# Value products of a differential attention: the exponents as the stationary side, 64 value columns streaming

## The chip, the cores and the metric

The kernel runs on 8 cores of one Trainium2 chip, a batch element on each core, with no exchange between them. The metric is the device time in microseconds of the slowest core. Engines are named as in the profile: PE is TensorE (PEld its weight loads), DVE VectorE, ACT ScalarE, POOL GpSimd, SP SyncE, which issues all DMAs.

## The reference

One pre-norm decoder layer for each of 8 batch elements of 1024 rows by 512: `x` goes through a differential self-attention, a cross-attention with a feed-forward part against `ctx_1024`, and an int8 product, each added to its input. The change is in the first of the three:

```python
q = (x @ Wq.T).reshape(B, T, 2 * H, hd)     # H = 8 heads, two maps each, hd = 32
k = (x @ Wk.T).reshape(B, T, 2 * H, hd)
v = (x @ Wv.T).reshape(B, T, H, 2 * hd)     # 64 value columns a head
...
scores = jnp.where(causal[None, None], scores, -jnp.inf)
attn = jax.nn.softmax(scores.astype(jnp.float32), axis=-1)
attn = attn.reshape(B, H, 2, T, T)
attn = attn[:, :, 0] - lam * attn[:, :, 1]
out = jnp.einsum('bhqk,bhkd->bhqd', attn, v)
out = layernorm(out) * (1.0 - LAMBDA_INIT)
```

## The kernel before

The layer is written out by hand for each engine, with semaphores. Three parts follow one another and overlap at their borders. First the projections of all eight row tiles, up to about 90 us. Then the attention, in `ATTEND_SLOTS` = 96 slots. In its second half, and after it, each of the eight row tiles goes through the output projection, the cross-attention, the feed-forward part and the int8 product; the table `WHEN` gives, for each tile and step, the slot in which PE does it, and the other engines follow one to five slots later. Every engine walks the same slots in the same order, so an instruction's place in its engine's queue is fixed, and only its semaphores move it in time.

The attention works on pairs `p` = 0 to 15: half `c = p // 8` of the queries (512 of them) and head `h = p % 8`. A slot is one key tile `j` of 128 keys of one pair: four slots a pair in the first half, eight in the second. For both maps `m` of the head a slot holds:

- PE, `score` (L645): keys by queries into a PSUM bank, 128 keys on the partitions, up to 512 queries in the columns, in f16. The last four key tiles of a pair lie on the diagonal; there only the columns from `span(p, j)` on are computed, 512, 384, 256 and 128 of them, and a 128x128 product adds the mask (L647).
- ACT, `exp` (L883): the exponentials, from PSUM to `prob`, in f32, `RING` = 3 slots deep. The second map's turn waits for the first's.
- PE, `multiply` (L663): one or two slots later (`VALUE_LAGS` = (2, 1), by half), values by exponentials in f32. The 64 value columns of the head are the stationary side, and the exponentials stream. Map 0 goes to the PSUM partitions 0 to 63 and map 1 to 64 to 127, so each half of the array works for one map. The last value column is all ones, so row 63 collects the sums of the softmax.

```python
last = pe.matmul(o_ps(p)[m * VD:(m + 1) * VD, q0:CHUNK], v_all[:, j, h * VD:(h + 1) * VD],
                 probs_of(p, j, m), start=(j == 0), stop=(j == key_tiles(p) - 1))
```

So a pair ends with its output turned, 128 rows (two maps of 64) by 512 queries, in one bank, and `HEAD_LAGS` says how many slots behind the pair's last key tile each closing step comes. ACT copies the bank to `oT_sb` (`copy_out`, L889). PE turns it back in four blocks of 128 into the same bank (`turn_out`, L670): then the queries are on the partitions, and the bank's columns are ordered by block of queries, map and value column. DVE reads the bank (`combine`, L1133 to L1153): sums, reciprocal, ratio, map 0 less lambda times map 1, and the row sums that centre it. ACT squares (L895), DVE and POOL form the variance and its root (L1158, L1162, L1451), DVE scales (L1169). `multiply` of a later pair waits with `combined` for the bank (`o_ps`).

Other users of PE in the first half are the last turns of queries and keys (L598) and the turns of the context (L718). SP loads queries and keys for the pairs from a scratch in device memory (`load_qk`, L482, 8 DMAs a pair in the first half, 12 in the second) and the context tiles (L489), all in one queue.

Of the kernel before, what the change touches and what calls it, by code (L numbers as in the profile page):

```python
# [29 lines left out]
ACT = mybir.ActivationFunctionType  # L30
# [3 lines left out]
P = 128  # L34
# [6 lines left out]
VD = C // HEADS  # L41
CHUNKS = 2
CHUNK = T // CHUNKS
CT = CHUNK // P
# [14 lines left out]
PAIRS = CHUNKS * HEADS  # L59


COPY, TURN_OUT, SQUARE, VARIANCE, NORM_HEAD = range(5)


HEAD_LAGS = ((1, 2, 5, 6, 8), (1, 2, 3, 4, 5), (0, 1, 2, 2, 3))
VALUE_LAGS = (2, 1)


def key_tiles(p):

    return CT * (p // HEADS + 1)


def keys_before(p):

    return sum(key_tiles(i) for i in range(p))
# [58 lines left out]
def reached(eng, sem, value):  # L135

    if value > 0:
        eng.wait_ge(sem, value)
# [10 lines left out]
def spread(ap, shape):  # L149
    return ap.unsqueeze(2).broadcast_to(shape)  # L150
# [21 lines left out]
def decoder_layer(nc, x, context, wq_t, wk_t, wv_t, wproj_t, lq1, lk1, lq2, lk2, w1_t, b1, w2_t, b2, gamma, beta,  # L172
                  rhs_t, rope, out):
    with ExitStack() as ctx:
        def sb(name, shape, dt=F32):
            return ctx.enter_context(nc.sbuf_tensor(name, shape, dt))

        def sem(name):
            return nc.alloc_semaphore(name)

        def sems(names):
            return [sem(n) for n in names.split()]


        ident, ident16, mask16, ones = sb("ident", [P, P]), sb("ident16", [P, P], F16), sb("mask16", [P, P], F16), \
# [6 lines left out]
        v_all, o_all = sb("v_all", [P, TILES, C]), sb("o_all", [P, TILES, C])  # L192
# [10 lines left out]
        a = Arena(attend_sb)  # L203
        qk_sb = a.take([2 * 3 * 2 * CHUNK], F16)
        prob = a.take([RING, 2, CHUNK])
        oT_sb = a.take([CHUNK])
        minus = a.take([CT, VD])
        qk_more = a.take([2 * 3 * CHUNK], F16)
        sums, inv, ratio, head_eps = sb("sums", [P, CT, 2]), sb("inv", [P, CT]), sb("ratio", [P, CT]), sb("head_eps", [P, 2, CT])
# [22 lines left out]
        a = Arena(shared)  # L232
# [17 lines left out]
        a = Arena(shared)  # L250
# [4 lines left out]
        for i in range(SETS):  # L255
            if i == CT:
                a = Arena(attend_sb)
# [7 lines left out]
        a = Arena(shared)  # L265
# [49 lines left out]
        def o_ps(p):  # L315

            return bank[:, (6, 7, 1)[p % 3] if p < HEADS else 6 + p % 2]
# [14 lines left out]
        def prod_ps(t):  # L332
# [16 lines left out]
            "qkT_ready qkT_hi qkT_lo")  # L349
        ctx_turned, gain_chain = sems("ctx_turned gain_chain")  # L350
        qk_loaded = [sem(f"qk_loaded{i}") for i in range(5)]
        (scored, expd, multiplied, o_copied, o_turned, head_sums_ready, inv_ready, ratio_ready, minus_ready, combined,
         completed) = sems(
            "scored expd multiplied o_copied o_turned head_sums_ready inv_ready ratio_ready minus_ready combined completed")
        weight_centred = sem("weight_centred")
        c_loaded = [sem(f"c_loaded{i}") for i in range(2)]
        v_hi, v_lo, keys_turned, keys_copied = sems("v_hi v_lo keys_turned keys_copied")
# [45 lines left out]
        def unit(p, j, m):  # L403
            return 2 * (keys_before(p) + j) + m

        def span(p, j):

            return max(j * P - p // HEADS * CHUNK, 0)
# [4 lines left out]
        def probs_of(p, j, m):  # L413
            return prob[:, (keys_before(p) + j) % RING, m, 0:CHUNK - span(p, j)]

        def attend_at(n):

            for p in range(PAIRS):
                if n < keys_before(p + 1):
                    return p, n - keys_before(p)  # L420
            return PAIRS, n - ATTEND_SLOTS

        def ended(n, step):

            return [p for p in range(PAIRS) if keys_before(p + 1) + HEAD_LAGS[(p >= HEADS - 1) + (p >= HEADS)][step] == n]

# [125 lines left out]
        def _(pe):  # L552
# [97 lines left out]
            def multiply(p, j):  # L650
                h = p % HEADS
                pe.wait_ge(expd, unit(p, j, 1) + 1)
                if j == 0:
                    reached(pe, combined, p - 2 if p < HEADS else p - 1)
                    if p == 2:
                        pe.wait_ge(qkT_lo, 2 * TILES)
                    if p == 0:
                        pe.wait_ge(qkT_lo, 2 * ATTENDING)
                    if p == 1:
                        pe.wait_ge(gain_chain, 1)  # L660
                q0 = span(p, j)
                for m in range(2):
                    last = pe.matmul(o_ps(p)[m * VD:(m + 1) * VD, q0:CHUNK], v_all[:, j, h * VD:(h + 1) * VD],  # L663
                                     probs_of(p, j, m), start=(j == 0), stop=(j == key_tiles(p) - 1))
                last.then_inc(multiplied, 1)

            def turn_out(p):
                pe.wait_ge(o_copied, p + 1)
                for b in range(CT):
                    last = pe.transpose(o_ps(p)[:, b * P:(b + 1) * P], oT_sb[:, b * P:(b + 1) * P], ident[:, :])  # L670
                last.then_inc(o_turned, 1)

            def scores(n):
                p, j = attend_at(n)
# [4 lines left out]
            def values(n):  # L679

                for c, lag in enumerate(VALUE_LAGS):
                    p, j = attend_at(n - lag)
                    if n >= lag and p < PAIRS and p // HEADS == c:
                        multiply(p, j)
                for p in ended(n, TURN_OUT):
                    turn_out(p)

            def turn(t, lag, src, dt=F32):

# [142 lines left out]
        def _(act):  # L832
# [50 lines left out]
                    act.activation(probs_of(p, j, m), s_ps(n)[:, span(p, j):CHUNK], ACT.Exp, scale=MAP_SCALE  # L883
                                   ).then_inc(expd, 1)

            def copy_out(p):
                act.wait_ge(multiplied, keys_before(p + 1))
                reached(act, o_turned, p)
                act.activation(oT_sb, o_ps(p), ACT.Copy).then_inc(o_copied, 1)  # L889

            def square_heads(p):
                c, h = divmod(p, HEADS)
                act.wait_ge(completed, p + 1)
                reached(act, head_var_ready, 2 * p)
                act.activation(head_squares[:, :, :], o_all[:, c * CT:(c + 1) * CT, h * VD:(h + 1) * VD], ACT.Square  # L895
                               ).then_inc(squared, 1)

            def attend(n):

                for p in ended(n, COPY):  # L900
                    copy_out(p)
                for p in ended(n, SQUARE):
                    square_heads(p)

# [90 lines left out]
        def _(dve):  # L995
# [132 lines left out]
            def combine(p):  # L1128

                c, h = divmod(p, HEADS)  # L1130
                dve.wait_ge(o_turned, p + 1)
                src = o_ps(p).rearrange("p (b m d) -> p b m d", b=CT, m=2)
                dve.tensor_copy(sums[:, :, :], src[:, :, :, DIMS]).then_inc(head_sums_ready, 1)  # L1133
                dve.wait_ge(head_sums_ready, p + 1)
                if p == 0:
                    dve.wait_ge(lam_chain, 7)
                dve.reciprocal(inv[:, :], sums[:, :, 1]).then_inc(inv_ready, 1)
                reached(dve, head_var_ready, 2 * (p - 1))
                dve.scalar_tensor_tensor(head_eps[:, p % 2], sums[:, :, 0], HEAD_EPS, sums[:, :, 0], op0=ALU.mult, op1=ALU.mult
                                         ).then_inc(inv_ready, 1)  # L1140
                dve.wait_ge(inv_ready, 2 * p + 1)
                dve.scalar_tensor_tensor(ratio[:, :], sums[:, :, 0], lam[:, :], inv[:, :], op0=ALU.mult, op1=ALU.mult
                                         ).then_inc(ratio_ready, 1)
                dve.wait_ge(ratio_ready, p + 1)
                dve.tensor_tensor(minus[:, :, 0:DIMS], src[:, :, 1, 0:DIMS], spread(ratio[:, :], [P, CT, DIMS]), ALU.mult
                                  ).then_inc(minus_ready, 1)
                dve.wait_ge(minus_ready, p + 1)
                o_h = o_all[:, c * CT:(c + 1) * CT, h * VD:(h + 1) * VD]
                dve.tensor_tensor(o_h[:, :, 0:DIMS], src[:, :, 0, 0:DIMS], minus[:, :, 0:DIMS], ALU.subtract
                                  ).then_inc(combined, 1)  # L1150
                dve.wait_ge(combined, p + 1)

                dve.tensor_reduce(o_h[:, :, DIMS], o_h[:, :, 0:DIMS], AX, ALU.add, negate=True).then_inc(completed, 1)  # L1153

            def head_vars(p):

                dve.wait_ge(squared, p + 1)
                dve.tensor_reduce(head_sq[:, :], head_squares[:, :, :], AX, ALU.add).then_inc(head_var_ready, 1)  # L1158
                dve.wait_ge(head_var_ready, 2 * p + 1)
                dve.wait_ge(inv_ready, 2 * p + 2)  # L1160
                reached(dve, head_fac_ready, p)
                dve.scalar_tensor_tensor(head_var[:, :], head_sq[:, :], 1.0 / VD / (1.0 - LAMBDA_INIT) ** 2, head_eps[:, p % 2],  # L1162
                                         op0=ALU.mult, op1=ALU.add).then_inc(head_var_ready, 1)
# [5 lines left out]
                dve.tensor_tensor(o_h, o_h, spread(head_fac[:, :], [P, CT, VD]), ALU.mult).then_inc(heads_normed, 1)  # L1169

            def attend(n):
                for p in ended(n, TURN_OUT):
                    combine(p)
                for p in ended(n, VARIANCE):
                    head_vars(p)
                for p in ended(n, NORM_HEAD):
                    norm_heads(p)
# [111 lines left out]
            def slot(n):  # L1289
                if n >= ATTEND_SLOTS:  # L1290
                    attend(n)
# [285 lines left out]
```

## Time and profile before

| | us |
|---|---|
| median of 3 runs | 451.2 |
| lowest and highest run | 449.8, 451.83 |
| the profiled execution | 451.69 |
| its span, slowest core (core 3) | 449.9 |
| spans of the 8 cores | 446.8 to 449.9 |

Busy time is the time in which an engine has at least one instruction running, and a share is of the span. A PE record runs from the start of a matmul to a modelled end behind its last column, and the next matmul can start before that; how long one keeps the engine is read from the distance of two starts. `128*64` and `128*128` are the rows and columns of the array that an instruction uses, and `128x512 f32` is what streams. Each core's mean granted clock was 0.960 to 0.971 of 2.4 GHz.

### The profile page before, as it was taken

To read this page: it belongs to the slowest core of one execution; us is meant where nothing else is said; L and a number is where in the kernel's file an instruction comes from. 1 tells how busy PE (TensorE), PEld (TensorE's weight loads), DVE (VectorE), ACT (ScalarE), POOL (GpSimd) and SP (SyncE) were. 2 spreads that over 40 slices of the span, in tenths; PEclk is the share of its full clock that TensorE was granted. 3 is DMA by queue.
4 is the path that set the end of the run, shared out by engine and by line. 5 is a ranking of instruction groups with operands and counts; after the bars stand their busy time and mean duration, and the time that the engine had idled before them with its cause. 6 is when DMAs were issued, how large, how long until landed. Compare 5 with 4: busy or idle time off the path is not lost.

```text
span 449.9 us, 6311 instructions; the slowest of 8 cores (446.8 to 449.9 us)
## 1 busy us (share of the span) xinstructions
PE 403.3 (90%) x2177; PEld 186.8 (42%) x2177; DVE 300.2 (67%) x570; ACT 186.9 (42%) x368; POOL 141.8 (32%) x189
## 2 busy tenths in 40 slices
PE   0989999898999999999999999999969989999705
PEld 0444555453444334444444443433335434554302
DVE  3799998756767586765378287285846534675893
ACT  4352544467566555455235334345521222212232
POOL 3035775524434340320230141130324110230263
PEclk9999999989899999999999999999969989999956
DMA  7726734599754853231030030400111000000001
GB/s 216 227 77 169 160 117 98 92 176 198 184 145 86 174 141 70 95 88 31 0 72 0 2 75 20 80 16 0 46 53 44 1 0 1 1 0 1 0 23 70
DMA packets 33023, 34.29 MB, mean 76 GB/s; under 512 B 5344, under 2 KB 23776, under 8 KB 32992
## 3 DMA queue, kind: packets, MB, share of 16 engines
q1 hardware_dynamic: 32992, 33.90, 30.9%
q8 instruction: 17, 0.28, 0.3%
q14 instruction: 14, 0.11, 0.1%
HBM read 27.59 MB, written 6.29 MB: 75 GB/s over the span
## 4 chain that ended last, share of the span: by engine, by line
PE 70%; DVE 13%; ACT 6%; DMA 4%; issue 3%; SPq 1%; POOL 1%; POOLq 0%; ACTq 0%; DVEq 0%
PE bank L663 13%; PE bank L704 11%; PE bank L747 9%; PE bank L731 9%; PE bank L645 6%; PE bank L570 6%; PE bank L693 3%; DMA shared<-in_x 3%; PE bank L581 3%; ACT attend_sb L883 2%; PE bank L755 2%; PE bank L670 2%; PE bank L598 2%; DVE small L1201 1%; DMA shared<-in_ctx 1%
## 5 line engine op out<-in xcount | busy, mean ns | idle before, releaser
L883 ACT ACTIVATE attend_sb<-bank 128x512 f32<-128x512 f32 (+1 forms) x192 | 83.8, 493 | 106.7 <-PE bank L647 56.4
L663 PE MATMUL bank<-attend_sb,v_all 128*64 128x512 f32 (+3 forms) x384 | 84.5, 521 | 0.0
L645 PE MATMUL bank<-attend_sb 128*128 128x512 f16 (+1 forms) x192 | 52.3, 332 | 2.7 <-DVE shared L1076 1.0
L1461 POOL TENSOR_TENSOR small<-small,eps 128x1 f32<-128x1 f32 x32 | 7.6, 238 | 126.1 <-DVE small L1203 126.0
L570 PE MATMUL bank<-shared 128*128 128x512 f16 x192 | 43.8, 386 | 0.0
L1451 POOL TENSOR_TENSOR head_fac<-head_var,half 128x4 f32<-128x4 f32 x16 | 18.3, 1145 | 55.0 <-DVE head_var L1162 54.9
L645 PEld LDWEIGHTS bank<-attend_sb 128*128 128x128 f16 x192 | 17.9, 98 | 38.6 <-ACT attend_sb L883 24.6
L731 PE MATMUL bank<-shared 128*128 128x512 f16 x144 | 32.1, 379 | 0.2 <-DVE shared L1195 0.2
L747 PE MATMUL bank<-shared 128*128 128x512 f16 x144 | 32.1, 379 | 0.0
L663 PEld LDWEIGHTS bank<-attend_sb,v_all 128*64 128x64 f32 x384 | 19.2, 136 | 25.1 <-issue 20.7
L570 PEld LDWEIGHTS bank<-shared 128*128 128x128 f16 x192 | 19.2, 100 | 22.0 <-issue 1.6
L647 PE MATMUL bank<-mask,ident 128*128 128x128 f16 x128 | 25.8, 221 | 0.0
L693 PE MATMUL bank<-ident,shared 128*128 128x128 f32 (+1 forms) x96 | 13.7, 266 | 12.0 <-DVE shared L1281 9.7
L1439 POOL TENSOR_TENSOR shared<-shared 128x1024 f32<-128x1024 f32 x8 | 18.8, 2352 | 10.5 <-DVE shared L1076 10.5
L581 PE MATMUL bank<-shared 128*128 128x512 f16 x96 | 21.9, 379 | 0.2 <-DVE shared L999 0.2
L1195 DVE TENSOR_TENSOR shared<-bank,shared 128x512 f16<-128x512 f32 x18 | 12.3, 683 | 13.8 <-ACT shared L907 13.7
L747 PEld LDWEIGHTS bank<-shared 128*128 128x128 f16 x144 | 13.8, 98 | 18.4 <-issue 2.6
L1446 POOL TENSOR_TENSOR shared<-shared 128x1024 f32<-128x1024 f32 x8 | 18.9, 2358 | 6.7 <-DVE shared L1088 6.7
L731 PEld LDWEIGHTS bank<-shared 128*128 128x128 f16 x144 | 13.8, 98 | 17.2 <-issue 1.4
L907 ACT ACTIVATE shared<-bank 128x512 f16<-128x512 f32 x24 | 14.4, 602 | 15.2 <-PE bank L693 15.2
L1231 DVE TENSOR_REDUCE small<-bank 128x1 f32<-128x1024 f32 x8 | 9.8, 1223 | 15.5 <-PE bank L731 15.5
L1463 POOL TENSOR_TENSOR small<-small,half 128x1 f32<-128x1 f32 x32 | 19.2, 600 | 2.5
(190 smaller groups left out, 720.5 us busy)
## 6 DMA issues: line engine op xcount, KB each, us to landing
attend_sb<-qk_scratch SPq DMA_DIRECT2D x160, 64.0 KB, 2.8
shared<-in_ctx SPq DMA_DIRECT2D x16, 256.0 KB, 5.9
qk_scratch<-shared SPq DMA_DIRECT2D x16, 256.0 KB, 3.8
shared<-in_x SPq DMA_DIRECT2D x14, 256.0 KB, 4.0
shared<-in_L_xattn_W_t SPq DMA_DIRECT2D x4, 512.0 KB, 5.5
out<-shared SPq DMA_DIRECT2D x6, 256.0 KB, 2.0
attend_sb<-in_L_attn_Wq_t SPq DMA_DIRECT2D x2, 512.0 KB, 7.4
attend_sb<-in_L_attn_Wk_t SPq DMA_DIRECT2D x2, 512.0 KB, 10.3
```

The source lines that it names most:

```text
L570: last = pe.matmul(dst, xnT[:, slot, a_, c], w_qkv[n][:, b_, c], start=(c == 0 and (a_, b_) == (0, 0)), stop=(c == KC - 1 and a_ == 1))
L581: last = pe.matmul(v_ps(t), xnT[:, t % 2, a_, c], w_qkv[2][:, b_, c], start=(c == 0 and (a_, b_) == (0, 0)), stop=(c == KC - 1 and a_ == 1))
L645: last = pe.matmul(s_ps(n)[:, q0:CHUNK], key, qk[:, 0, m, q0:CHUNK], start=True, stop=not diagonal(p, j))
L647: last = pe.matmul(s_ps(n)[:, q0:q0 + P], ident16[:, :], mask16[:, :], start=False, stop=True)
L663: last = pe.matmul(o_ps(p)[m * VD:(m + 1) * VD, q0:CHUNK], v_all[:, j, h * VD:(h + 1) * VD], probs_of(p, j, m), start=(j == 0), stop=(j == ...
L693: last = pe.transpose(bank_[:, c * P:(c + 1) * P], src[:, c * P:(c + 1) * P], by[:, :])
L704: last = pe.matmul(prod_ps(t), turned_sb[SET[t]][:, a_, c], w_[:, b_, c], start=(c == 0 and (a_, b_) == (0, 0)), stop=(c == KC - 1 and a_ ...
L731: last = pe.matmul(wide_ps(t)[:, n * C:(n + 1) * C], turned_sb[SET[t]][:, a_, k], keys, start=(k == 0 and (a_, b_) == (0, 0)), stop=(k == ...
L747: last = pe.matmul(prod_ps(t), probsT[SET[t]][:, a_, k], v_ctx[:, b_, k], start=(k == 0 and (a_, b_) == (0, 0)), stop=(k == TILES - 1 and ...
L883: act.activation(probs_of(p, j, m), s_ps(n)[:, span(p, j):CHUNK], ACT.Exp, scale=MAP_SCALE).then_inc(expd, 1)
L1446: pool.tensor_tensor(qkr[:, t % 2], cos_part, sin_part, ALU.add).then_inc(qkr_ready, 1)
L1463: pool.tensor_tensor(n_rstd[s], n_var[s], half[:, 0:1], ALU.pow).then_inc(n_factors[name], 1)
```

## The change

Stationary and streaming sides of the value products change places. A block of 128 queries of the exponentials (128 keys by 128 queries) is the stationary side, and the head's 64 value columns stream. The result then has the queries on the partitions, and it is written to the columns that the turned bank had: `(2 * b + m) * 64` for block `b` and map `m`. For a slot of 512 columns there are eight matmuls of the program in place of two. `start` stands on the first of a pair alone and `stop` on the last key tile's. `copy_out`, `turn_out`, `oT_sb` and the semaphores `o_copied` and `o_turned` go, and `combine` waits for `multiplied` at the slot at which it waited for `o_turned`. `HEAD_LAGS` loses its first column; its other entries stay.

```diff
-COPY, TURN_OUT, SQUARE, VARIANCE, NORM_HEAD = range(5)
-HEAD_LAGS = ((1, 2, 5, 6, 8), (1, 2, 3, 4, 5), (0, 1, 2, 2, 3))
+COMBINE, SQUARE, VARIANCE, NORM_HEAD = range(4)
+HEAD_LAGS = ((2, 5, 6, 8), (2, 3, 4, 5), (1, 2, 2, 3))
...
-        oT_sb = a.take([CHUNK])
...
-                q0 = span(p, j)
-                for m in range(2):
-                    last = pe.matmul(o_ps(p)[m * VD:(m + 1) * VD, q0:CHUNK], v_all[:, j, h * VD:(h + 1) * VD],
-                                     probs_of(p, j, m), start=(j == 0), stop=(j == key_tiles(p) - 1))
+                first = span(p, j) // P
+                for b in range(first, CT):
+                    for m in range(2):
+                        last = pe.matmul(o_ps(p)[:, (2 * b + m) * VD:(2 * b + m + 1) * VD],
+                                         probs_of(p, j, m)[:, (b - first) * P:(b - first + 1) * P],
+                                         v_all[:, j, h * VD:(h + 1) * VD], start=(j == b == m == 0),
+                                         stop=(j == key_tiles(p) - 1 and m == 1))
                 last.then_inc(multiplied, 1)
-
-            def turn_out(p):
-                pe.wait_ge(o_copied, p + 1)
-                for b in range(CT):
-                    last = pe.transpose(o_ps(p)[:, b * P:(b + 1) * P], oT_sb[:, b * P:(b + 1) * P], ident[:, :])
-                last.then_inc(o_turned, 1)
...
-                for p in ended(n, TURN_OUT):
-                    turn_out(p)
...
-            def copy_out(p):
-                act.wait_ge(multiplied, keys_before(p + 1))
-                reached(act, o_turned, p)
-                act.activation(oT_sb, o_ps(p), ACT.Copy).then_inc(o_copied, 1)
...
-                for p in ended(n, COPY):
-                    copy_out(p)
...
-                dve.wait_ge(o_turned, p + 1)
+                dve.wait_ge(multiplied, keys_before(p + 1))
...
-                for p in ended(n, TURN_OUT):
+                for p in ended(n, COMBINE):
```

PE's queue before, in the third slot of a pair in the first half (L645 scores, L647 masks, L663 value products, here of the pair's first key tile, two slots behind its scores; L670 the turns of the output of the pair before, L718 turns of the context):

```order
L645 MATMUL bank<-attend_sb 128x256
L647 MATMUL bank<-mask,ident 128x128
L663 MATMUL bank<-attend_sb,v_all 64x512 x2
L670 MATMUL bank<-ident,attend_sb 128x128 x4
L718 MATMUL bank<-ident,shared 128x128 x8
L645 MATMUL bank<-attend_sb 128x128
```

The same place of PE's queue in the changed kernel, whose line numbers differ by 1 for the scores and masks (L644, L646) and by 6 for the turns of the context (L712):

```order
L644 MATMUL bank<-attend_sb 128x256
L646 MATMUL bank<-mask,ident 128x128
L663 MATMUL bank<-v_all,attend_sb 128x64 x8
L712 MATMUL bank<-ident,shared 128x128 x8
L644 MATMUL bank<-attend_sb 128x128
```

Nothing has changed its place; L670 is gone, and the two matmuls of 512 columns are eight of 64.

## Rows read from the trace of the kernel before

**Rows 1.** The page: span and busy times.

```profile
span 449.9 us, 6311 instructions; the slowest of 8 cores (446.8 to 449.9 us)
...
PE 403.3 (90%) x2177; PEld 186.8 (42%) x2177; DVE 300.2 (67%) x570; ACT 186.9 (42%) x368; POOL 141.8 (32%) x189
```

**Rows 2.** The page: the chain that ended last, by engine and by line.

```profile
PE 70%; DVE 13%; ACT 6%; DMA 4%; issue 3%; SPq 1%; POOL 1%; POOLq 0%; ACTq 0%; DVEq 0%
PE bank L663 13%; PE bank L704 11%; PE bank L747 9%; PE bank L731 9%; PE bank L645 6%; PE bank L570 6%; PE bank L693 3%; DMA shared<-in_x 3%; PE bank L581 3%; ACT attend_sb L883 2%; PE bank L755 2%; PE bank L670 2%; PE bank L598 2%; DVE small L1201 1%; DMA shared<-in_ctx 1%
```

**Rows 3.** Busy time of each engine in three stretches: us from:to, length, PE, PEld, DVE, ACT, POOL, PEclk, DMA.

```profile
114.00:137.50 23.50, 23.50 (x171) 10.73 (x168) 15.60 (x46) 14.96 (x40) 11.60 (x9) 0.93 0.56 145
137.50:229.00 91.50, 89.28 (x507) 38.04 (x504) 58.18 (x116) 44.77 (x92) 21.51 (x27) 1.00 0.36 87
229.00:328.00 99.00, 95.25 (x507) 40.25 (x504) 65.00 (x139) 42.66 (x90) 22.66 (x33) 1.00 0.15 33
```

**Rows 4.** Groups by shape, TensorE: instructions, busy us, mean ns.

```profile
L663 PE MATMUL bank<-attend_sb,v_all 128*64 128x512 f32 x192 | 52.6, 627 | 0.0
...
L663 PE MATMUL bank<-attend_sb,v_all 128*64 128x128 f32 x64 | 7.0, 298 | 0.0
```

**Rows 5.** Timeline of TensorE from 120.4 us: start, duration, engine, line, operation.

```profile
120.44 0.22 PE L645 MATMUL bank<-attend_sb 128*128 128x128 f16 x1
120.49 0.22 PE L647 MATMUL bank<-mask,ident 128*128 128x128 f16 x1
120.64 0.87 PE L663 MATMUL bank<-attend_sb,v_all 128*64 128x384 f32 x4
121.44 0.39 PE L645 MATMUL bank<-attend_sb 128*128 128x512 f16 x1
...
123.06 0.22 PE L647 MATMUL bank<-mask,ident 128*128 128x128 f16 x1
123.21 0.44 PE L663 MATMUL bank<-attend_sb,v_all 128*64 128x128 f32 x4
123.58 0.28 PE L645 MATMUL bank<-attend_sb 128*128 128x256 f16 x1
...
127.08 0.39 PE L645 MATMUL bank<-attend_sb 128*128 128x512 f16 x1
```

**Rows 6.** Line 670: duration min/median/max, and who waited.

```profile
L670 PE MATMUL bank<-ident,attend_sb x64: 272/273/329, 98.4 to 326.9; 128*128 128x128 f32 x64
...
  DVE sums L1133: 10.6, 9
```

**Rows 7.** Timeline of TensorE: a turn of four blocks.

```profile
98.40 0.66 PE L670 MATMUL bank<-ident,attend_sb 128*128 128x128 f32 x4
```

**Rows 8.** Timeline of TensorE: eight f16 turns right behind a wait.

```profile
107.56 0.62 PE L718 MATMUL bank<-ident,shared 128*128 128x128 f16 x8 [0.19 <-DVE shared L1181]
```

**Rows 9.** Groups by shape, ScalarE.

```profile
L883 ACT ACTIVATE attend_sb<-bank 128x512 f32<-128x512 f32 x96 | 52.2, 597 | 65.2 <-PE bank L645 49.3 <-PE bank L647 15.7
...
L889 ACT ACTIVATE attend_sb<-bank 128x512 f32<-128x512 f32 x16 | 9.7, 603 | 0.5 <-PE bank L663 0.5
...
L883 ACT ACTIVATE attend_sb<-bank 128x128 f32<-128x128 f32 x32 | 7.2, 280 | 18.9 <-PE bank L647 18.9
L895 ACT ACTIVATE head_squares<-o_all 128x256 f32<-128x256 f32 x16 | 6.7, 421 | 5.5 <-DVE o_all L1153 4.4 <-DVE head_var L1162 1.1
```

**Rows 10.** Timeline of SyncE: the loads of one head.

```profile
113.94 3.73 SPq L482 DMA_DIRECT2D attend_sb<-qk_scratch  x8
117.71 0.42 SPq L489 DMA_DIRECT2D shared<-in_ctx  x1
```

**Rows 11.** Timeline: the last head leaves the attention.

```profile
325.88 0.60 ACT L889 ACTIVATE attend_sb<-bank 128x512 f32<-128x512 f32 x1 [0.54 <-PE bank L663]
...
327.23 0.17 DVE L1133 COPY sums<-bank 128x8 f32<-128x8 f32 x1 [1.22 <-PE bank L670]
```

**Rows 12.** Waits of the weight loads, 145 to 328 us: total, times, longest.

```profile
PEld bank L645 <- ACT attend_sb L883: 19.4, 28, 1.1
```

More of the change, by code:

```diff
@@ L351, in decoder_layer @@
         qk_loaded = [sem(f"qk_loaded{i}") for i in range(5)]
-        (scored, expd, multiplied, o_copied, o_turned, head_sums_ready, inv_ready, ratio_ready, minus_ready, combined,
+        (scored, expd, multiplied, head_sums_ready, inv_ready, ratio_ready, minus_ready, combined,
          completed) = sems(
-            "scored expd multiplied o_copied o_turned head_sums_ready inv_ready ratio_ready minus_ready combined completed")
+            "scored expd multiplied head_sums_ready inv_ready ratio_ready minus_ready combined completed")
         weight_centred = sem("weight_centred")
```

## The prediction

> **What bounds the kernel now.** I read the head of the page first. The slowest core's span is 449.9 us, and TensorE is busy for 90% of it [rows 1]. The chain that ended last says whether that busy time counts: 70% of it is PE, and the largest single item is line 663, the value products, with 13%; the turns of line 670 have 2% of their own [rows 2]. Then I cut the attention, some 90 to 328 us, into stretches. PE is busy for 23.5 of 23.5 us in the first half's steady part and for about 97% afterwards, while VectorE has 64 to 66% and ScalarE 43 to 64% [rows 3]. So TensorE's time in the attention is the time of the kernel there, and the question is what a value product really takes of it. Busy time can't tell that, since the record of a matmul holds a tail in which the next one already runs; starts can.
>
> **The value products today.** An f32 matmul of the program is two instructions in the trace, so the 192 instructions of the widest form [rows 4] are 48 key tiles by two maps. With the three narrow forms of 64 instructions this makes 96 visits to line 663, of 48×4 + 16×(3+2+1) = 288 blocks of 128 queries. In a visit of three blocks 0.80 us pass from its start to the start of what follows, 0.37 us in a visit of one block [rows 5], at the granted clock of 1.00, the level of 2.4 GHz, that nearly all of the attention has [rows 3]. That is 0.43/2 = 0.215 us for a block of both maps, and 0.37 − 0.215 = 0.155 us that belong to the visit whatever its width. A further part lies ahead of it: from one short f16 matmul to the next 0.05 us pass (120.44 to 120.49), but from the last mask product to the value product 0.15 us (120.49 to 120.64, 123.06 to 123.21), so 0.095 us more [rows 5]. A visit costs 0.25 us besides its streaming. The rows show what differs there: line 663 works on 128*64, two maps side by side, everything around it on 128*128. I read the 0.095 us on either side as the array emptying between the two shapes, and the remaining 0.06 us as the load of the first weights, which nothing covers. In all: 288 × 0.215 = 61.9 us and 96 × 0.25 = 24.0 us, together 85.9 us.
> The Trainium skill (TensorEngine Tiling, "Key Properties") says that a change of tiling mode drains TensorE; by that rule, the trace agrees, with the 0.095 us of each border.
>
> **The value products after the change.** All of line 663 is 128*128 then, like its neighbours. No shape changes, and the first load of a visit can run beside the mask or score product ahead of it. So I cost the border at nothing; its cover is one running matmul of 0.05 us or more [rows 5], and without it a visit costs one load of 0.06 us again (96 × 0.06 = 5.8 us at most). The streaming: 288 blocks × 2 maps × 2 instructions = 1152 instructions, each of 64 f32 columns. What one takes no row shows, because no f32 load of 128 columns stands before so short a stream. Bounds from near rows:
> - Below: the stream alone. A block of 128 f32 columns takes 0.215/2 = 0.107 us per instruction [rows 5], so 64 columns take 0.054 us; sum 62.2 us. The queue delivers at about that rate: eight f16 turns right behind a wait take 0.62 us, less one record of 0.22 us over seven, 0.057 us each [rows 5, 8].
> - Above: an f32 turn of a 128-column block has the same load and 128 columns to stream. Four take 0.66 us; without the first one's 0.33 us of record, 0.33/3 = 0.11 us each [rows 6, 7]. Sum 126.7 us. Whether its load or its stream makes the 0.11 us can't be seen in this pace alone.
> - Between them: the longest record of such a turn is 329 ns where the median is 273 [rows 6]. The first of a row waits for its own load, so a load of 128 f32 columns holds a stream up by 0.056 us. If loads were not hidden beside streams, the pace of the turns would be 0.056 + 0.107 = 0.16 us, and it is 0.11. So a load of 0.056 us would run beside a stream of 0.054 us, and I take 0.058 us, with a little for the hand-over: 1152 × 0.058 = 66.8 us. It is nearest to the lower row.
> The Trainium skill (TensorE: Matmul & The Clock Gate, "LDWEIGHTS (loading the stationary operand)") gives P/1.2 ns, 107 ns for 128 columns, and says under the weight-path modes that the fast load wins nothing for fp32; the estimate by that page is 1152 × 0.107 = 123 us, and its sum would be slower than today. TensorEngine Tiling ("When to Use Tiling") recommends, for 64 columns on the streaming side, just the swap with two column tiles that the kernel has now.
>
> **The turns.** 16 heads × 4 turns × 0.11 = 7.0 us go, and with them the uncovered load of 0.056 us ahead of each head's four, of which some 0.045 come on top of what every visit's end is charged with above: 0.7 us. Together 7.7 us. The copies of line 889 go as well, 16 × 603 ns = 9.7 us of ScalarE [rows 9]. PE doesn't stop for them except at the end, so they give room and not time.
>
> **The end of the attention.** There the last head's copy starts at 325.88, and VectorE begins to combine at 327.23 [rows 11]. Of these 1.35 us, 0.6 are turns that I have counted; 0.7 us of copy and its hand-over are gained once, since nothing else covers them.
>
> **What is given back.** The gross gain is 85.9 − 66.8 + 7.7 + 0.7 = 27.5 us: per head of the first half 10 blocks × (0.215 − 0.232) + 4 × 0.25 + 0.48 = 1.3 us, of the second 26 blocks and 8 visits: 2.0 us. Engines that had air have less. A head of the first half takes 5.6 us now (first product at 121.44, the next head's at 127.08 [rows 5]) and would take 4.3. ScalarE's share of one: eight exponentials at (597 + 280)/2 ns = 3.5 us and 0.42 us of squares [rows 9], 3.9 us; VectorE's, 66% of 5.6 us [rows 3], 3.7 us; SyncE's loads 3.73 + 0.42 = 4.15 us in one queue [rows 10]. None is above 4.3 us, all are near it, in an order that fits imperfectly. I let such a head take 4.6 us: 8 × 0.3 = 2.4 us back. In the second half each step of a query tile goes from PE through ScalarE and VectorE back to PE; where PE waits at the end of it, what PE saved meanwhile is lost. The score products alone waited with their loads for an exponential 28 times there [rows 12]. I estimate a dozen to fifteen such waits, each eating one or two visits' saving of 0.25 us: 4 us. Net 27.5 − 2.4 − 4 = 21 us. VectorE's own order doesn't change: it combines at the same place, waiting for line 663 instead of line 670, which held it up nine times, by 10.6 us in all [rows 6].
>
> **Sum.** The profiled execution took 451.7 us (span 449.9), 0.5 above the median of 451.2. 451.7 − 21 gives 430.7; I say **430 us**.
>
> **Rivals.**
> - **The load sets the pace (slower).** A load of 128 f32 columns holds the load path for 0.11 us, though its stream may start halfway. For it: the turns' pace of 0.11 us fits it as well as it fits their stream [rows 7], and today's loads carry 64 columns. Against it: the 0.056 us above. Then 1152 × 0.11 = 126.7 us in place of 66.8, 59.9 more, and the waits above vanish behind PE: 451.7 − 27.5 + 59.9 = 484 us. It decides from a pace of 0.058 + 27.5/1152 = 0.082 us on. The Trainium skill's load rule, above, is this rival.
> - **The gain goes into waits.** In the first half ScalarE or VectorE sets the head at 5 us (5.6 us back), and in the second PE waits 9 us more for them: 451.7 − 27.5 + 14.6 = 439 us. For it: 3.9 and 3.7 of 4.3 us above. Against it: in the second half, four fifths of the attention, both stay under 75%: 65.0 us of VectorE in 99 − 9 us [rows 3].
> - **Nothing is given back, and a pace of 0.054 us.** 451.7 − 27.5 − 1152 × 0.004 = 419.6 us. For it: the stream alone. Against it: the load's 0.056 us, and the waits already there [rows 12]. This is the lower end.
>
> **Chances.** Forecast, 424 to 436 us: 0.67. Load-bound, 470 to 490 us: 0.15. Gain into waits, 436 to 448: 0.13. Nothing given back, 419 to 424: 0.05. The range of 419 to 448 us leaves out the load-bound case. A measurement of this kernel tells 0.5% from no change: faster by more than that 0.84, within it 0.01, slower 0.15.
>
> **What would show it.** In the profile after: line 663 with 1152 instructions, 128x64 on 128*128, starts 56 to 60 ns apart (rival: 107 and more); from the last mask product to line 663 and from its last stream to the next product under 0.06 us in place of 0.155 and 0.155; no line 670 and no copy; the attention some 21 us shorter, the stretches before and after it unchanged. More than 10 us of PE idle in the attention would be the second rival. The forecast is wrong if the pace is above 0.07 us.

## The result: 5.9% slower, and the profile after

The changed kernel takes 475.8 us in the profiled execution (span 474.0), where the kernel before takes 451.7. In some executions of nearly every kernel here the cores of a die had a mean granted clock below 0.95 in place of 0.97 (here those of 490.9 and 518.9 us); the ratio leaves these out and sets 475.8 and 479.8 us against 449.8 to 451.8: 1.0589, with a 95% interval of 1.0543 to 1.0635; from here on cores of the same clock are compared where the runs allow it. The forecast was 430 us, in a range of 419 to 448; what came is the rival "The load sets the pace", for which 484 us was worked out.

The page of the changed kernel: its span, its busy times, and the chain that ended last.

```profile
span 474.0 us, 7688 instructions; the slowest of 8 cores (472.4 to 474.0 us)
...
PE 434.2 (92%) x2881; PEld 296.2 (62%) x2881; DVE 300.0 (63%) x570; ACT 179.4 (38%) x352; POOL 141.2 (30%) x189
...
PE 86%; DVE 7%; ACT 3%; DMA 2%; issue 1%; POOL 1%; POOLq 0%; SPq 0%; ACTq 0%; DVEq 0%
PE bank L663 27%; PE bank L698 11%; PE bank L569 9%; PE bank L725 9%; PE bank L741 9%; PE bank L644 6%; PE bank L580 4%; PE bank L687 3%; PE bank L749 2%; DMA attend_sb<-in_L_attn_Wq_t 2%; PE bank L597 1%; PE bank L646 1%; PE bank L732 1%; DVE small L1188 1%; PE bank L556 1%
```

PE's share of the chain rose from 70 to 86%, and that of line 663 from 13 to 27% [rows 2]. So the time is in the value products themselves, and not in a wait that they caused. Line 670 is gone, and so are the 16 copies; ScalarE's busy time fell from 186.9 to 179.4 us.

The windows of the changed kernel, in the columns of [rows 3]: the part ahead of the attention, four stretches of the attention, then the attention as a whole and what follows it. The attention is taken to end where VectorE combines the last head (line 1120, which starts at 353.6 us):

```profile
0.00:90.00 90.00, 76.44 (x378) 38.97 (x378) 73.07 (x98) 40.01 (x65) 44.91 (x64) 1.00 0.58 147
90.00:114.00 24.00, 23.87 (x199) 22.54 (x198) 12.38 (x34) 13.27 (x34) 7.11 (x5) 0.86 0.73 164
114.00:137.50 23.50, 23.45 (x235) 22.05 (x235) 17.70 (x50) 11.86 (x33) 10.34 (x9) 1.00 0.64 160
137.50:229.00 91.50, 90.99 (x720) 73.03 (x718) 52.25 (x105) 42.25 (x86) 20.36 (x22) 1.00 0.33 84
229.00:352.00 123.00, 122.52 (x871) 90.49 (x870) 70.88 (x145) 43.90 (x93) 25.74 (x38) 1.00 0.12 29
...
90.00:353.60 263.60, 262.43 (x2036) 209.71 (x2035) 153.21 (x334) 111.73 (x247) 63.56 (x72) 0.99 0.29 72
353.60:474.00 120.40, 95.36 (x472) 47.49 (x469) 73.75 (x139) 27.66 (x42) 32.73 (x54) 0.91 0.05 18
```

The same view of the kernel before, with the first stretch of its attention apart; there the last head is combined (line 1133) at 327.2 us:

```profile
0.00:90.00 90.00, 75.74 (x380) 38.69 (x380) 73.61 (x98) 40.49 (x66) 45.25 (x64) 1.00 0.56 145
90.00:114.00 24.00, 22.13 (x155) 10.88 (x153) 14.67 (x40) 16.29 (x41) 8.07 (x5) 0.93 0.95 187
90.00:327.20 237.20, 229.94 (x1331) 99.87 (x1329) 152.75 (x334) 118.68 (x262) 63.83 (x72) 0.99 0.36 81
327.20:449.90 122.70, 97.64 (x472) 48.25 (x469) 73.84 (x139) 27.73 (x42) 32.71 (x54) 0.88 0.05 18
```

Ahead of the attention nothing changed, 90 us in both. The attention takes 263.6 us in place of 237.2, 26.4 more, and what follows it 120.4 in place of 122.7, at granted clocks of 0.91 and 0.88. So all of the loss is in the attention. PE idles there for 263.6 − 262.43 = 1.2 us, before for 237.2 − 229.94 = 7.3 us. PE is full, and its products have become costly.

What one costs is seen in two views. Line 663 in the changed kernel, durations min/median/max:

```profile
L663 PEld LDWEIGHTS bank<-v_all,attend_sb x1152: 187/192/337, 90.4 to 353.2; 128*128 128x128 f32 x192
L663 PE MATMUL bank<-v_all,attend_sb x1152: 219/275/421, 90.5 to 353.3; 128*128 128x64 f32 x192
```

The timeline of TensorE at the place of [rows 5]:

```profile
120.37 0.22 PE L646 MATMUL bank<-mask,ident 128*128 128x128 f16 x1
120.43 1.95 PE L663 MATMUL bank<-v_all,attend_sb 128*128 128x64 f32 x16
122.22 0.61 PE L712 MATMUL bank<-ident,shared 128*128 128x128 f16 x8
```

And the timeline of its weight loads at the same place:

```profile
120.38 1.87 PEld L663 LDWEIGHTS bank<-v_all,attend_sb 128*128 128x128 f32 x16
```

From the start of the 16 products at 120.43 to the next instruction at 122.22 pass 1.79 us, 0.112 us each; the 16 loads follow one another at (1.87 − 0.192)/15 = 0.112 us too. The forecast had a pace of 0.058 us. The loads' row has no gap. The borders vanished as foretold: 0.06 us from the mask product to the first value product (120.37 to 120.43), where 0.15 us stood before.

### The profile page after: what moved, and what is told of

Read it like the earlier page. It is cut to its first block, busy times and chain, and to the rows that moved or that the text cites. A ratio compares the mean times of both kernels' runs of the same rounds, so it can differ in the third digit from the quotient of the medians.

```text
span 474.0 us, 7688 instructions; the slowest of 8 cores (472.4 to 474.0 us)
## 1 busy us (share of the span) xinstructions
PE 434.2 (92%) x2881; PEld 296.2 (62%) x2881; DVE 300.0 (63%) x570; ACT 179.4 (38%) x352; POOL 141.2 (30%) x189
## 4 chain that ended last, share of the span: by engine, by line
PE 86%; DVE 7%; ACT 3%; DMA 2%; issue 1%; POOL 1%; POOLq 0%; SPq 0%; ACTq 0%; DVEq 0%
PE bank L663 27%; PE bank L698 11%; PE bank L569 9%; PE bank L725 9%; PE bank L741 9%; PE bank L644 6%; PE bank L580 4%; PE bank L687 3%; PE bank L749 2%; DMA attend_sb<-in_L_attn_Wq_t 2%; PE bank L597 1%; PE bank L646 1%; PE bank L732 1%; DVE small L1188 1%; PE bank L556 1%
## 5 line engine op out<-in xcount | busy, mean ns | idle before, releaser
L663 PEld LDWEIGHTS bank<-v_all,attend_sb 128*128 128x128 f32 x1152 | 140.4, 194 | 7.2
L663 PE MATMUL bank<-v_all,attend_sb 128*128 128x64 f32 x1152 | 144.1, 276 | 0.0
L644 PE MATMUL bank<-attend_sb 128*128 128x512 f16 (+1 forms) x192 | 51.3, 328 | 2.3 <-DVE shared L1063 1.1
L644 PEld LDWEIGHTS bank<-attend_sb 128*128 128x128 f16 x192 | 21.0, 112 | 9.9 <-ACT attend_sb L877 2.6
L646 PE MATMUL bank<-mask,ident 128*128 128x128 f16 x128 | 25.8, 221 | 0.0
L1211 DVE SCALAR_TENSOR_TENSOR shared<-bank,small,shared 128x512 f32<-128x512 f32 x6 | 4.5, 750 | 25.7 <-PE bank L741 25.7
```

The costliest lines, as they stand in the source:

```text
L644: last = pe.matmul(s_ps(n)[:, q0:CHUNK], key, qk[:, 0, m, q0:CHUNK], start=True, stop=not diagonal(p, j))
L646: last = pe.matmul(s_ps(n)[:, q0:q0 + P], ident16[:, :], mask16[:, :], start=False, stop=True)
L663: last = pe.matmul(o_ps(p)[:, (2 * b + m) * VD:(2 * b + m + 1) * VD], probs_of(p, j, m)[:, (b - first) * P:(b - first + 1) * P], v_all[:, ...
```

## The experiments

Most of them ask what the 0.112 us is; e4 tests the term of the turns, e5, e9 and e10 repeat kernels. Theory 1: the load of 128 f32 columns holds the load path that long, and the stream lies beneath it. The rivals: the stream or the instruction has a floor, load and stream add, or PE's time doesn't decide the kernel's.

**e1: only 32 value columns stream**

```diff
-                        last = pe.matmul(o_ps(p)[:, (2 * b + m) * VD:(2 * b + m + 1) * VD],
+                        last = pe.matmul(o_ps(p)[:, (2 * b + m) * VD:(2 * b + m) * VD + 32],
...
-                                         v_all[:, j, h * VD:(h + 1) * VD], start=(j == b == m == 0),
+                                         v_all[:, j, h * VD:h * VD + 32], start=(j == b == m == 0),
```

> The changed kernel with 32 of the 64 value columns streaming in each of the 1152 instructions (half of the heads' outputs is left out). Theory 1, the load sets the pace: a load of 128 f32 columns holds the load path for 0.11 us and the stream lies beneath it, so the starts stay 0.112 us apart and the time stays at 474 to 478 us. Theory 2, load and stream one after the other, 0.056 us each with nothing beneath: the stream falls to 0.029 us, the starts to 0.085 us apart, 1152 x 0.027 = 31 us less, 445 to 450 us.

Measured: 546.7 to 551.8 us, which neither theory had foretold. The timeline shows a row of 16 at full clock, and an earlier one:

```profile
290.26 1.87 PE L663 MATMUL bank<-v_all,attend_sb 128*128 128x32 f32 x16
...
150.17 3.57 PE L663 MATMUL bank<-v_all,attend_sb 128*128 128x32 f32 x16
153.55 1.04 PE L712 MATMUL bank<-ident,shared 128*128 128x128 f16 x8
```

Two stretches of it by window:

```profile
108.00:206.00 98.00, 98.00 (x502) 89.56 (x501) 32.56 (x90) 29.85 (x70) 19.30 (x14) 0.50 0.36 78
206.00:285.00 79.00, 78.46 (x469) 58.95 (x469) 35.98 (x61) 26.61 (x53) 11.60 (x15) 0.77 0.24 67
```

With 0.192 us, the shortest record of such a product, the starts are (1.87 − 0.192)/15 = 0.112 us apart: the pace is that of 64 columns, so the stream doesn't set it. The time is the clock's: in the first stretch, with PE busy for all of its 98 us, the granted clock was 0.50, the level of 1.2 GHz, on seven of the eight cores (0.50 to 0.51; the eighth had 0.71). There the row of 16 takes 153.55 − 150.17 = 3.38 us, 0.211 us each, so the load slows with the clock. Half of 98 us and 0.23 of 79 us are 67 us, of the 71 us by which the span is longer (545.0 against 474.0). Both time forecasts missed; the pace spoke for theory 1.

**e2: 128 value columns stream, both maps into the same 128 columns of the bank**

```diff
-                        last = pe.matmul(o_ps(p)[:, (2 * b + m) * VD:(2 * b + m + 1) * VD],
+                        last = pe.matmul(o_ps(p)[:, b * P:(b + 1) * P],
...
-                                         v_all[:, j, h * VD:(h + 1) * VD], start=(j == b == m == 0),
+                                         v_all[:, j, min(h, 6) * VD:min(h, 6) * VD + P], start=(j == b == m == 0),
```

> The changed kernel with 128 columns (two heads' values) streaming in each of the 1152 instructions, both maps into the same 128 columns of the bank (outputs of the attention are not the reference's). Theory 1 (load sets the pace): a stream of 0.107 us still lies beneath the load, starts 0.110 to 0.114 us apart, 474 to 478 us. Theory 2 (one after the other): 0.056 + 0.107 = 0.163 us apart, 1152 x 0.051 = 59 us more, about 535 us.

Measured: 479.6 us in the profile, 480.2, 492.2 and 558.1 in the others; spans of the profile 475.6 to 477.8 at a clock of 0.97. Its timeline:

```profile
121.34 1.56 PE L663 MATMUL bank<-v_all,attend_sb 128*128 128x128 f32 x12
122.73 0.38 PE L644 MATMUL bank<-attend_sb 128*128 128x512 f16 x1
```

1.39 us for 12, 0.116 each, with twice the columns. The ratio to the kernel before, 1.0376 (1.0313 to 1.0439), is against a lower clock of that kernel (461.0 to 464.7 us on this chip) and says nothing; the spans do: 128 columns cost some 3 us more than 64 in the whole kernel (spans of 472.4 to 474.0). Pace and time are a little above theory 1's 0.114 us and 478 us, and far from theory 2's 0.163 and 535. Stream and load don't add.

**e3: 96 of the 128 queries of a block are loaded**

```diff
-                        last = pe.matmul(o_ps(p)[:, (2 * b + m) * VD:(2 * b + m + 1) * VD],
-                                         probs_of(p, j, m)[:, (b - first) * P:(b - first + 1) * P],
+                        last = pe.matmul(o_ps(p)[0:96, (2 * b + m) * VD:(2 * b + m + 1) * VD],
+                                         probs_of(p, j, m)[:, (b - first) * P:(b - first) * P + 96],
```

> The changed kernel with 96 of each block's 128 queries in the stationary side (a quarter of the queries' outputs is left out), 64 columns streaming as before. Theory 1 (load sets the pace, in proportion to its columns): 0.107 x 96/128 = 0.080 us and 0.004 of hand-over, starts 0.084 us apart, 1152 x 0.028 = 32 us less; some of it given back to waits that come up again: 444 to 452 us. Theory 2 (one after the other): 0.042 + 0.056 = 0.098 us apart, 16 us less, 458 to 462 us.

Measured: spans of 445.3 to 447.5 us on the three cores of 0.967 to 0.971, 453.4 to 463.7 us on the others; runs of 451.5 to 465.5. Its timeline:

```profile
121.21 1.18 PE L663 MATMUL bank<-v_all,attend_sb 128*96 128x64 f32 x12
122.23 0.38 PE L644 MATMUL bank<-attend_sb 128*128 128x512 f16 x1
```

1.02 us for 12, 0.085 us each, where theory 1 had 0.084. A quarter of the loaded columns takes a quarter of the pace and 1152 × 0.027 = 31 us of the sum away; the spans fell by some 27, and the time of 451.5 us lies in theory 1's range. So the load is the bound, by its columns: 0.112 us for 128, 0.085 for 96. The rule of the Trainium skill (TensorE: Matmul & The Clock Gate, "LDWEIGHTS (loading the stationary operand)"), the columns divided by 1.2 in ns, gives 107 and 80 ns; by that rule, the trace agrees at the granted clock of 1.00, with 5 ns more in either case; at 0.50 the rule's 107 ns stand against the 211 of e1's row, and the measurement decides.

**e4: the kernel before without copies and turns**

```diff
-                for p in ended(n, TURN_OUT):
-                    turn_out(p)
...
-                for p in ended(n, COPY):
-                    copy_out(p)
...
-                dve.wait_ge(o_turned, p + 1)
+                dve.wait_ge(multiplied, keys_before(p + 1))
```

> The kernel before without the copies of line 889 and the turns of line 670, the combination reading the bank as the value products leave it (so the heads' outputs are not the reference's). The value products with their borders stay. By the prediction's terms 7.7 us of turns and 0.7 us at the end of the attention go, with up to a third of it given back to waits: 443 to 446 us. Rival, the turns lie beside work that sets the time anyway: less than 2 us, 449.5 us or more.

Measured: 442.2 to 442.6 us (one run 456.2), just below the expected 443 to 446. On cores with a granted clock of 0.966 to 0.968 the spans are 439.1 to 440.6, those of the kernel before in the runs beside it 446.2 to 447.3, 7 us less. The terms of the turns and the end of the attention, 7.7 + 0.7 = 8.4 us, had about the right size, and some 1.4 us of them did not come through, within the third that was allowed for. The ratio of 0.9565 (0.9521 to 0.9609) again compares with the lower clock.

**e5: the kernel before, once more**, without an edit, beside e6 to e8.

> The kernel before, unchanged, as a run of its own beside the others: gives the spans and granted clock of each core on the chip that is used. 449.5 to 452 us if its cores have a mean granted clock of 0.96 to 0.97; a time above 455 us should come with a lower one.

Measured: 461.8 to 463.2 us. The cores of its profile:

```profile
core 0: 449.2 us, clock 0.964
core 1: 443.5 us, clock 0.975
core 2: 460.5 us, clock 0.927
core 3: 461.4 us, clock 0.926
```

The same program takes 443.5 to 449.2 us where the clock was 0.964 to 0.975, and some 460 us where it was 0.93. Most of that lies behind the attention: the last value product starts at 321.4 us in core 1 and at 323.7 in core 3, and from 328 us on the granted clock is 0.91 and 0.76.

**e6: each block of 128 queries as two of 64, in the two halves of the array**

```diff
-                        last = pe.matmul(o_ps(p)[:, (2 * b + m) * VD:(2 * b + m + 1) * VD],
-                                         probs_of(p, j, m)[:, (b - first) * P:(b - first + 1) * P],
-                                         v_all[:, j, h * VD:(h + 1) * VD], start=(j == b == m == 0),
-                                         stop=(j == key_tiles(p) - 1 and m == 1))
+                        for q in range(2):
+                            at_ = (b - first) * P + q * VD
+                            last = pe.matmul(o_ps(p)[q * VD:(q + 1) * VD, (2 * b + m) * VD:(2 * b + m + 1) * VD],
+                                             probs_of(p, j, m)[:, at_:at_ + VD],
+                                             v_all[:, j, h * VD:(h + 1) * VD], start=(j == b == m == 0),
+                                             stop=(j == key_tiles(p) - 1 and m == 1))
```

> The changed kernel with each block of 128 queries loaded as two blocks of 64, side by side in the two halves of the array (128*64, 2304 instructions), the same 64 value columns streaming through both. Theory 1 (a load costs 0.84 ns a column, one after another in one half, but the halves load at the same time and streams lie beneath): 0.056 to 0.060 us for a pair, 1152 x 0.058 = 66.8 us; the borders come back, 96 x 0.25 = 24 us; against 85.9 + 8.4 us of before, 3.5 us less than before: 446 to 449 us. Theory 2 (the two loads share one path): 0.11 us a pair, 1152 x 0.11 + 24 = 151 us, 500 us or more.

Measured: 445.7, 447.0 and 447.9 us, and 460.7 to 490.3 in three other runs; spans of the profile 441.1 to 445.2. Its timeline:

```profile
120.38 0.22 PE L646 MATMUL bank<-mask,ident 128*128 128x128 f16 x1
120.53 0.69 PE L665 MATMUL bank<-v_all,attend_sb 128*64 128x64 f32 x16
121.15 0.34 PE L644 MATMUL bank<-attend_sb 128*128 128x384 f16 x1
...
122.51 1.15 PE L665 MATMUL bank<-v_all,attend_sb 128*64 128x64 f32 x32
123.59 0.62 PE L714 MATMUL bank<-ident,shared 128*128 128x128 f16 x8
```

The same 128 queries are loaded, as two loads in place of one. Of the 1.08 us from 122.51 to 123.59 some 0.155 belong to the border, as before the change; the other 0.925 are 16 pairs, 0.058 us a pair. The weight loads of the line, durations min/median/max:

```profile
L665 PEld LDWEIGHTS bank<-v_all,attend_sb x2304: 132/138/232, 89.5 to 322.2; 128*64 128x64 f32 x192
```

A load of 64 columns has a record of 138 ns, one of 96 has 165 (e3), one of 128 has 192: 27 ns for every 32 columns, so by its record a load in half of the array isn't faster by itself. Yet the loads start 0.029 us apart, so the two halves load at the same time, and the pace that I forecast is reached, by another way than I thought. The borders are back (0.15 us from 120.38 to 120.53). The sum: 66.8 + 24.0 − 85.9 − 8.4 = −3.5 us. Measured, on cores with a clock of 0.966 to 0.968: 442.8 to 446.1 against 445.9 to 447.8 of the kernel before on this chip, 3 us less in the mean.

**e7: the changed kernel with exponentials and values in f16**

```diff
-        v_all, o_all = sb("v_all", [P, TILES, C]), sb("o_all", [P, TILES, C])
+        v_all, o_all = sb("v_all", [P, TILES, C], F16), sb("o_all", [P, TILES, C])
...
-        prob = a.take([RING, 2, CHUNK])
+        prob = a.take([RING, 2, CHUNK], F16)
```

> The changed kernel with exponentials and values in f16 in place of f32 (less precise), which makes one instruction of each matmul: 576, with loads as short as those of the scores (0.011 us). Theory 1 (the f32 load set the pace): starts 0.028 to 0.057 us apart, 16 to 33 us in all in place of 129; ScalarE sets the first half, so much of it is given back: 390 to 412 us. Theory 2 (128 columns of any stationary side cost 0.11 us when little streams): 576 x 0.11 = 64 us, 420 us or more.

Measured: 449.1 to 450.9 us (one run 459.6), clocks of 0.88 to 0.93. Two of its windows:

```profile
88.00:110.00 22.00, 13.20 (x152) 10.05 (x153) 15.29 (x39) 15.12 (x38) 8.52 (x5) 0.81 0.93 185
110.00:200.00 90.00, 69.44 (x634) 41.83 (x632) 63.13 (x143) 48.46 (x109) 29.19 (x28) 0.93 0.53 126
```

Its timeline of TensorE, from 96.66 us:

```profile
96.66 0.39 PE L663 MATMUL bank<-v_all,attend_sb 128*128 128x64 f16 x8
...
100.92 0.39 PE L644 MATMUL bank<-attend_sb 128*128 128x512 f16 x1 [3.33 <-DMA attend_sb<-qk_scratch]
```

A row of eight takes 0.23 us (96.66 to 96.89), 0.029 us each, at theory 1's lower bound and far from theory 2's 0.11, and there are 576 instructions: 17 us in all for line 663. But the time of 390 to 412 us did not come. PE is busy for 13.2 of 22 us, the others and the loads (3.33 us of waiting for queries and keys at 100.92) are behind, and the clock falls to 0.81. With a cheap product the kernel has another bound.

**e8: the turns of the kernel before as f32 products with the unit matrix**

```diff
-                    last = pe.transpose(o_ps(p)[:, b * P:(b + 1) * P], oT_sb[:, b * P:(b + 1) * P], ident[:, :])
+                    last = pe.matmul(o_ps(p)[:, b * P:(b + 1) * P], oT_sb[:, b * P:(b + 1) * P], ident[:, :], start=True, stop=True)
```

> The kernel before with the turns of line 670 as products with the unit matrix, f32, the same block of 128 columns as stationary side. Theory: the load of an f32 product takes twice that of a turn, so the weight load's record is 0.19 us in place of 0.14 and the first stream of a turn waits 0.11 us in place of 0.056, two instructions a block, starts 0.11 us apart; 16 x 0.5 us more, 459 us. Rival: the load is the same for both and only a short stream makes it slow: record 0.14 us, first wait 0.056 us.

Measured: 455.5 us in the profile (others 467.0 and 467.9), spans of 450.4 to 453.7. At a clock of 0.966 to 0.968 they are 451.4 to 453.5 against 445.9 to 447.8 of the kernel before on this chip, 6 us more, where the expectation had 8. Line 670 in e8, durations min/median/max:

```profile
L670 PEld LDWEIGHTS bank<-ident,attend_sb x128: 186/192/192, 98.1 to 330.6; 128*128 128x128 f32 x128
L670 PE MATMUL bank<-ident,attend_sb x128: 275/275/377, 98.1 to 330.7; 128*128 128x128 f32 x128
```

And the load of the same line in the kernel before, where it is a turn:

```profile
L670 PEld LDWEIGHTS bank<-ident,attend_sb x64: 138/141/143, 98.4 to 326.8; 128*128 128x128 f32 x64
```

This is the decisive view for the forecast. The data and the shapes are the same, 128x128 in f32, but the load's record is 192 ns for a product and 141 for a turn, and the first of a row has 377 − 275 = 102 ns of waiting where a turn has 329 − 273 = 56. Also, a turn is one instruction in the trace and an f32 product two (128 in place of 64).

**e9, e10: e6 and the changed kernel once more**, without an edit.

> The version with blocks of 64 queries in both halves of the array once more, with more rounds, against the kernel before: 0.984 to 0.992 of its time (visits 3.5 us shorter by the terms, waits given up at the end of each head 2 to 3 us); rival, no difference that a measurement tells: 0.996 to 1.004.

> The changed kernel once more on the same chip as the version with blocks of 64: 1.053 to 1.060 of the kernel before, starts of line 663 0.112 us apart.

e9: 457.7 to 480.0 us; six cores of 0.967 to 0.975 have spans of 441.1 to 445.6, two of 0.933 have 455.6 and 455.9. The kernel before took 449.3 to 451.1 us and 460.8 to 462.1 on this chip. At a clock of 0.966 to 0.968 the cores of e9 have 442.6 to 445.9 in all its runs, those of the kernel before 445.7 to 448.1: some 3 us or 0.7% less, just short of the expected 0.8 to 1.6%. e10: 489.0 to 491.7 us, with spans of 471.3 to 473.8 at 0.97 and 486.7 to 489.0 at 0.93: the loss is there again, at either clock.

**e11: the kernel before with exponentials and values in f16**, by the two lines of e7.

> The kernel before (values stationary, 512 columns streaming, two maps side by side) with exponentials and values in f16 in place of f32. The streaming falls from 0.215 to 0.055 us a block, 46 us less in sum, the borders and turns stay (24 + 8.4 us). If what held the f16 run of the changed kernel up was the rest of the kernel (ScalarE, VectorE, GpSimd and their order), this one ends within 5 us of it, 440 to 450 us, though its PE has 15 us more to do; if PE's own time counted, 12 us or more above it.

Measured: 440.3 us in the profile, 450.8 to 467.9 in five others; spans of 432.2 to 438.6 at clocks of 0.93 to 0.95. It ends below e7 (449.1 to 450.9), and not the 12 us or more above it that were expected if PE's own time counted. At the same granted clock, 0.925 to 0.937, cores of e7 took 429.6 to 436.0 us and cores of e11 436.2 to 439.9, so of the 15 us of PE's work that e7 saves some 5 come through. In f16 PE's time in the value products decides only a part.

**e12: e6 a third time**

> The version with blocks of 64 queries in both halves of the array a third time, for an interval, since the clock of one die was down in the last comparison: 0.984 to 0.993 of the kernel before in runs whose cores have a mean granted clock of 0.96 to 0.975, spans of 441 to 446 us; rival, no difference: 446.8 us or more on cores with that clock.

Measured: 446.4 to 446.9 us in three runs, 459.9 in one and 486.3 to 505.8 in four. Three cores of its profile:

```profile
core 0: 484.5 us, clock 0.853
...
core 6: 441.0 us, clock 0.971
core 7: 443.4 us, clock 0.967
```

Where the clock was 0.97 the span is 441 to 443 us, as in e6 and as expected (441 to 446); two cores at 0.85 needed 484. The ratio of 0.9654 (0.962 to 0.9687) is against the kernel before at its lower clock (460.1 to 464.4). So e6 beats the kernel before by some 0.8% at the same clock (445.7 to 447.9 against 449.0 to 451.8). But in 6 of the 22 runs of this version in e6, e9 and e12 some cores had a mean clock below 0.9, and in none of 40 of the kernel before. Whether its 2304 short instructions bring that about was not tested.

## Why the prediction was wrong

- **What bounds the kernel: right.** TensorE's time in the attention is the kernel's there: all of the loss lies in it, and in e4 8.4 us less of PE's work gave 7 us of time.
- **The value products today: supported in part.** The 61.9 us of streaming stand in e6's sum, which came out within 1 us. The 24.0 us of borders stand on both of its sides, so it doesn't test them; no run took the borders away alone.
- **The border at nothing: right.** 0.06 us from mask to value product in place of 0.15, and its cover holds even with a load of 0.112 us.
- **The streaming, step "Between them": wrong, and this is the failure.** It put the load of 128 f32 columns at 0.056 us, from the first turn of a row, and let it run beside a stream of 0.054 us. Load and stream do lie beside one another (e1, e2), but the load of an f32 product is 0.112 us. The 56 ns were those of a turn, whose load has a record of 141 ns; the same reading on a product gives 102 ns (e8). The term was 1152 × 0.112 = 129.0 us in place of 66.8, 62.2 us more. The sentence that closed the step, "nearest to the lower row", chose by the wrong likeness: a turn shares its shape with the new product, not its kind. The upper row, 0.11 us, gave 126.7 and was the right end, but by luck: it took a turn's load for a product's as well, and a turn with a load of 0.056 us keeps its pace of 0.11 by its stream of 0.107. The estimate by the load rule of the Trainium skill (TensorE: Matmul & The Clock Gate, "LDWEIGHTS (loading the stationary operand)"), 123 us, was near it too, and I set it aside for the 56 ns; for a turn's load the traces do show only half of that rule's 107 ns.
- **Turns and end of the attention: about right**, 7 us in e4 for 8.4.
- **Given back, 2.4 + 4 us: not tested by the changed kernel.** With PE slower, hardly anything else could be late; its 1.2 us of idling show it. Of the 8.4 us of e4 some 1.4 did not come through, of the 3.5 us of e6 hardly anything was lost. In e7 and e11 such waits did eat a gain, far more than I had allowed for, but there the clock fell as well.
- **The size of the rival.** By its terms 129.0 − 94.3 (85.9 + 7.7 + 0.7) = 34.7 us would be lost, and the span grew by 24.1. Of the 10.6 us between, 7.3 − 1.2 = 6.1 are PE's waits before the change, which vanished behind the longer products; the rival said so and gave them no number. Another 2.3 lie behind the attention, where the granted clock was 0.91 in place of 0.88. In the attention it takes and gives about the same: 0.93 to 0.86 in 90 to 114 us, 0.93 to 1.00 in 114 to 137.5. The last 2 us I can't place.

## What to carry to other kernels

When the sides of a product are swapped, count the columns loaded and the columns streamed per unit of work: here 64 loaded for 512 streamed became 128 loaded for 64, and the pace went over to the load. Take the load's price from the same kind of instruction in the same type; that of a turn was half that of a product. Where the load bounds, splitting the stationary block over the halves of the array halves it (0.112 to 0.058 us), at the price of the border.

## What the runs showed of the hardware

- An f32 product's load took 0.112 us for 128 columns, 0.085 for 96, both at the granted clock of 1.00, and 0.211 for 128 at 0.50. Per column that is 0.87 ns at 2.4 GHz and 1.65 ns at 1.2 GHz, about two periods of the clock at either level; the 56 ns of a turn are about one. At 1.00 up to 128 streamed columns lay beneath the load (paces of 0.112, 0.112 and 0.116 us for 32, 64 and 128). In f16 the pace of the same shape was 0.029 us.
- Two loads into the two halves of the array ran at the same time: 0.058 us a pair.
- Streaming less can cost more: with 32 columns in place of 64, PE was busy for 98 of 98 us and its granted clock was 0.50. What raised or lowered the clock there wasn't isolated.
